# Adaptive-layernorm attention with a mixture of experts: keys loaded once, the mask made on the chip, and the opening reordered

**Profile.** One profiled execution on the slowest core, in us unless ns is written; L12 is line 12 of the kernel. 1 busy time (PEld: TensorE's weight loads), 2 busy tenths in 40 slices (PEclk: granted clock), 3 DMA queues, 4 the chain that ended last, 5 costly groups with the idle time before them and its releaser, 6 DMA issues.

```text
span 118.2 us, 2099 instructions; the slowest of 8 cores (114.7 to 118.2 us)
## 1 busy us (share of the span) xinstructions
PE 96.8 (82%) x459; PEld 76.8 (65%) x459; DVE 84.5 (72%) x218; ACT 67.4 (57%) x138; POOL 49.9 (42%) x48
## 2 busy tenths in 40 slices
PE   0006893889999999959899998999997999999680
PEld 0006772257669789939688885778885888888470
DVE  0257779942475289775409999999837999989992
ACT  0334653183338949343179967392959898989000
POOL 5200589759999999000000075000003627096600
PEclk9999999999999999995557999999999999999999
DMA  1999930550434450000000000001894000000002
GB/s 27 208 261 314 329 139 3 175 177 3 144 93 143 161 177 0 8 0 0 0 0 0 0 0 3 8 0 40 188 310 178 0 0 6 0 0 6 0 0 89
DMA packets 4076, 9.42 MB, mean 80 GB/s; under 512 B 600, under 2 KB 1112, under 8 KB 4064
## 3 DMA queue, kind: packets, MB, share of 16 engines
q1 hardware_dynamic: 3472, 8.41, 23.2%
q0 software_dynamic: 160, 0.52, 1.5%
q10 hardware_dynamic: 432, 0.36, 1.3%
HBM read 9.01 MB, written 0.28 MB: 79 GB/s over the span
## 4 chain that ended last, share of the span: by engine, by line
PE 56%; DVE 16%; issue 11%; DMA 7%; ACT 5%; SPq 1%; DVEq 1%; ACTq 0%
PE bank L383 14%; PE bank L385 12%; PE bank L384 12%; PE bank L469 8%; DMA xn<-keys 7%; PE bank L378 5%; DVE ln_work L792 4%; DVE a_lo L921 4%; PE bank L485 2%; ACT probs L679 2%; PE bank L506 2%; DVE xn L936 1%; DVE pick L881 1%; SPq L279 1%; ACT xn L615 1%
## 5 line engine op out<-in xcount | busy, mean ns | idle before, releaser
L921 DVE TENSOR_TENSOR a_lo<-probs,a_hi 128x512 fp32r<-128x512 f32 x36 | 28.4, 818 | 0.3
L679 ACT ACTIVATE probs<-bank,cols_sb 128x512 f32<-128x512 f32 x36 | 24.1, 689 | 7.3 <-PE bank L385 4.8
L362 POOL TENSOR_TENSOR xn<-xn 128x512 f32<-128x512 f32 x6 | 10.9, 1824 | 26.1 <-DVE xn L936 25.8
L345 POOL TENSOR_TENSOR w_lo<-raw,w_hi 128x1024 fp32r<-128x1024 f32 x9 | 21.3, 2364 | 1.3
L343 POOL CAST w_hi<-raw 128x1024 fp32r<-128x1024 f32 x9 | 9.6, 1070 | 21.6 <-PE bank L385 21.5
L383 PE MATMUL bank<-a_hi,w_hi 128*128 128x512 f32 (+1 forms) x40 | 15.3, 382 | 2.5 <-DVE a_lo L921 1.6
L383 PE MATMUL bank<-h_hi,w_hi 128*128 128x512 f32 (+1 forms) x40 | 16.7, 417 | 0.3 <-ACT probs L679 0.3
L384 PE MATMUL bank<-h_lo,w_hi 128*128 128x512 f32 (+1 forms) x40 | 16.2, 404 | 0.0
L385 PE MATMUL bank<-h_hi,w_lo 128*128 128x512 f32 (+1 forms) x40 | 16.2, 404 | 0.0
L913 DVE CAST a_hi<-probs 128x512 fp32r<-128x512 f32 x18 | 11.2, 625 | 6.6 <-ACT probs L679 6.6
L384 PE MATMUL bank<-a_lo,w_hi 128*128 128x512 f32 (+1 forms) x40 | 14.8, 370 | 0.0
(11 more groups left out here) (119 smaller groups left out, 159.2 us busy)
## 6 DMA issues: line engine op xcount, KB each, us to landing
raw<-experts SPq DMA_DIRECT2D x9, 512.0 KB, 3.9
probsT<-route_scratch SPq DMA_DIRECT2D x8, 256.0 KB, 7.4
xn<-keys SPq DMA_DIRECT2D x4, 256.0 KB, 6.4
wmod_sb<-wmod POOLq DMA_DIRECT2D x1, 256.0 KB, 8.0
x_own<-own SPq DMA_DIRECT2D x1, 256.0 KB, 9.6
mask_sb<-mask POOLq DMA_DIRECT2D x1, 256.0 KB, 8.7
out<-xT SPq DMA_DIRECT2D x2, 128.0 KB, 1.8
wqkv_sb<-wqkv ACTq DMA_DIRECT2D x1, 192.0 KB, 7.3
```

Source lines behind the costliest of these rows:

```text
L345: nc.gpsimd.tensor_tensor(w_lo[:, s % SPLIT, :], raw[:, s % RAW, :], w_hi[:, s % SPLIT, :].bitcast(F32), ALU.subtract).then_inc(w_ready, 1)
L362: nc.gpsimd.tensor_tensor(acc[:, :], acc[:, :], yw[:, u % 2, :], ALU.add).then_inc(acc_ready, 1)
L679: nc.scalar.activation(a_sb[:, u % 2, at], bank[UP_BANK[f]][:, :], ACT.Gelu, bias=cols_sb[:, COL_BU + u * FC + f:COL_BU + u * FC + f + 1]) ...
L921: nc.vector.tensor_tensor(a_lo[:, u % 2, at], a_sb[:, u % 2, at], a_hi[:, u % 2, at].bitcast(F32), ALU.subtract).then_inc(a_lo_done, 1)
```

**Old kernel.**

| | before |
|---|---|
| time, median of 3 runs (lowest to highest) | 119.21 us (118.61 to 120.9) |
| profiled execution, span of its slowest core | 118.2 us |
| spans of the 8 cores in it | 114.7 to 118.2 us |
| busy, share of the span: PE, DVE, ACT, POOL | 82%, 72%, 57%, 42% |
| chain that ended last: PE, DVE, issue, DMA, ACT | 56%, 16%, 11%, 7%, 5% |
| keys, 4 loads of 256 KB, issue to landing | 6.4 us |
| own tiles, 256 KB; mask, 256 KB, issue to landing | 9.6 us; 8.7 us |
| TensorE's share of the slices from 0 to 8.9 us | 0 |

**Reference program.**

```python
mod = (silu(c) @ wmod)                      # six rows: sa, ca, ga, sb, cb, gb
ga, gb = sign(ga) * max(|ga|, 0.25), sign(gb) * max(|gb|, 0.25)
h = layernorm(x) * (1 + ca) + sa
scores = (h @ Wq) @ (h @ Wk).T / sqrt(128)  # causal
x = x + ga * (softmax(scores) @ (h @ Wv))
h = layernorm(x) * (1 + cb) + sb
w = top2 of sigmoid(h @ gate_w.T + gate_bias), normalised
experts = sum_e w_e * (gelu(h @ Wu_e.T + bu_e) @ Wd_e.T + bd_e)
shared = 0.1 * (gelu(h @ sWu.T + sbu) @ sWd.T + sbd)
x = x + gb * (experts + shared)
```

**Modification.** The keys go to a buffer `x_in` and stay there; the normalised ones go to `xn`. The residual takes its own tiles from `x_in` rather than from a load of their own. The causal mask is no longer loaded: GpSimd makes a triangle (`before`), and VectorE adds the diagonal to it from four columns that come with `cols`. The second load of modulation weights moves from GpSimd's queue to ScalarE's, behind the others. ScalarE runs one Exp on a constant early. Of the four tiles of a key block ScalarE normalises two, GpSimd one and VectorE one; GpSimd's four stand ahead of its gates and splits. The three tables of steps are rewritten at their beginning.

```diff
-ON_ACT = 3
+ON_ACT, ON_POOL = slice(0, 2), 2
+ON_DVE = 3
 TENSOR_STEPS = """
-    mods_mm:0 mods_mm:1 score_w_mm:0 xT_mm:0 mask_mm:0 shift_mm:0 xT_mm:1 ga_mm:0 q_mm:0 q_mm:1 row_mm:0
-    mask_mm:2 s_mm:0 xT_mm:2 s_mm:1 xT_mm:3 pT_mm:0 s_mm:2 q_mm:2 q_mm:3 pv_mm:0 s_mm:3 s_mm:4 pT_mm:1 s_mm:5
+    mods_mm:0 score_w_mm:0 shift_mm:0 xT_mm:0 q_mm:0 mask_mm:0 xT_mm:1 mods_mm:1 s_mm:0 q_mm:1 mask_mm:2 s_mm:1
+    xT_mm:2 ga_mm:0 s_mm:2 pT_mm:0 xT_mm:3 row_mm:0 q_mm:2 s_mm:3 pv_mm:0 s_mm:4 q_mm:3 pT_mm:1 s_mm:5
 SCALAR_STEPS = """
-    silu_exp:0 guess:0 guess:1 norm_act:0 mods_out:0 norm_act:1 guess:2 xT_out:0 guess:3 xT_out:1 norm_act:2
-    norm_act:3 exp:0 xT_out:2 xT_out:3 pT_out:0 oT:0 exp:1 exp:2 pT_out:1 pT_out:2 exp:3 exp:4 exp:5 pT_out:3
+    silu_exp:0 guess:0 norm_act:0 guess:1 xT_out:0 norm_act:1 guess:2 xT_out:1 guess:3 norm_act:2 mods_out:0
+    norm_act:3 exp:0 xT_out:2 xT_out:3 pT_out:0 exp:1 exp:2 oT:0 pT_out:1 pT_out:2 exp:3 exp:4 exp:5 pT_out:3
 VECTOR_STEPS = """
-    stats:0 stats:1 stats:2 silu:0 stats:3 stats:4 moments:0 stats:5 stats:6 stats:7 silu:1 newton1:0 newton2:0
-    stats:8 stats:9 newton3:0 silu:2 stats:10 moments:1 stats:11 shift:0 stats:12 mods:0 newton1:1 stats:13
-    newton2:1 newton3:1 shift:1 norm_dve:0 stats:14 moments:2 score_w:0 norm_dve:1 stats:15 moments:3 newton1:2
-    q_bias:0 newton2:2 newton1:3 newton3:2 newton2:3 shift:2 value_g:0 q_out:0 newton3:3 q_out:1 shift:3
-    norm_dve:2 norm_dve:3 max:0 row:0 max:1 q_out:2 row_sum:0 max:2 neg_max:1 row_sum:1 max:3 max:4 q_out:3
-    row_inv:0 max:5 max:6 neg_max:2 row_inv:1 x1:0 stats2:0 max:7 moments2:0 max:8 max:9 x1:1 neg_max:3 stats2:1
+    stats:0 stats:1 silu:0 stats:2 silu:1 stats:3 silu:2 moments:0 stats:4 stats:5 newton1:0 newton2:0 stats:6
+    newton3:0 shift:0 stats:7 norm_dve:0 moments:1 mods:0 stats:8 score_w:0 newton1:1 newton2:1 stats:9 newton3:1
+    q_bias:0 shift:1 norm_dve:1 stats:10 stats:11 moments:2 mask:0 stats:12 stats:13 newton1:2 newton2:2 q_out:0
+    newton3:2 shift:2 norm_dve:2 stats:14 stats:15 moments:3 max:0 newton1:3 q_out:1 newton2:3 newton3:3 shift:3
+    norm_dve:3 value_g:0 max:1 row:0 max:2 neg_max:1 row_sum:0 q_out:2 row_inv:0 q_out:3 max:3 row_sum:1 max:4
+    max:5 max:6 neg_max:2 row_inv:1 x1:0 stats2:0 max:7 moments2:0 max:8 max:9 x1:1 neg_max:3 stats2:1
@@ sync
-                sync.dma_start(xn[:, group_cols(g)], keys[g]).then_inc(keys_in[g], 16)
-            sync.dma_start(x_own[:, :], own).then_inc(own_in, 16)
+                sync.dma_start(x_in[:, group_cols(g)], keys[g]).then_inc(keys_in[g], 16)
@@ gpsimd
-            pool.dma_start(wmod_sb[:, wmod_cols(2, 4)], wmod[:, wmod_cols(2, 4)]).then_inc(wmod_in[1], 16)
+            chained(nc.gpsimd.memset(before[:, :], 0.0))
+            nc.gpsimd.affine_select(out=before[:, :], in_=before[:, :], compare_op=ALU.is_gt, fill=MASKED, base=0,
+                                    pattern=[[-1, P]], channel_multiplier=1).then_inc(ident_ready, 1)
...
-            pool.dma_start(mask_sb[:, :], mask).then_inc(mask_in, 16)
-            pool.wait_ge(mask_in, 16)
-            nc.gpsimd.tensor_copy(mask_r[:, :], mask_sb[:, :]).then_inc(mask_ready, 1)
+            def normalise(g):
+                pool.wait_ge(rstd_ready, g + 1)
+                at = group_cols(g, 1, ON_POOL)
+                nc.gpsimd.tensor_scalar(xn[:, at], x_in[:, at], moments[:, g, ON_POOL, 0:1],
+                                        ln_work[:, g, RSTD, ON_POOL:ON_POOL + 1], ALU.subtract,
+                                        ALU.mult).then_inc(xn_pool, 1)
+
+            for g in range(GROUPS):
+                normalise(g)
...
-            pool.wait_ge(own_in, 16)
+            for g in range(GROUPS):
+                pool.wait_ge(keys_in[g], 16)
             pool.wait_ge(row_ready, 1)
-            x_own_tiles = x_own[:, :].rearrange("p (n d) -> p n d", d=P)
-            nc.gpsimd.tensor_tensor(x_own_tiles, x_own_tiles, shift_row[:, :].unsqueeze(1).broadcast_to([P, TILES, P]),
+            nc.gpsimd.tensor_tensor(x_own[:, :].rearrange("p (g d) -> p g d", d=P),
+                                    x_in[:, :].rearrange("p (g k) -> p g k", k=GROUP)[:, :, 0:P], shift_row[:, :].unsqueeze(1).broadcast_to([P, TILES, P]),
                                     ALU.add).then_inc(residual_ready, 1)
@@ tensor
+                pe.wait_ge(xn_pool, g + 1)
                 pe.wait_ge(xn_dve, g + 1)
                 pe.wait_ge(xn_act, g + 1)
...
-                    pe.wait_ge(mask_ready, 2)
+                    pe.wait_ge(mask_ready, 1 + SHARE)
@@ scalar
             act.dma_start(wqkv_sb[:, :], wqkv).then_inc(wqkv_in, 16)
+            act.dma_start(wmod_sb[:, wmod_cols(2, 4)], wmod[:, wmod_cols(2, 4)]).then_inc(wmod_in[1], 16)
+
+            act.wait_ge(ident_ready, 1)
+            nc.scalar.activation(table[:, :], eps[:, :], ACT.Exp)
@@ vector
+            def mask_tile(r):
+                nc.vector.scalar_tensor_tensor(out=mask_r[:, tile_cols(r)], in0=ident[:, :],
+                                               scalar=cols_sb[:, COL_DIAG + r:COL_DIAG + r + 1], in1=before[:, :],
+                                               op0=ALU.mult, op1=ALU.add).then_inc(mask_ready, 1)
```

More of the change, by code:

```diff
@@ L91, with adaln_attention_moe @@
 WEIGHED = ((), (), (0,), (), (), (1, 2), (3, 4), (5,), (6,))
-def adaln_attention_moe(nc, keys, own, mask, cols, wqkv, wmod, experts, out):
+def adaln_attention_moe(nc, keys, cols, wqkv, wmod, experts, out):
     D = P
@@ L125, in adaln_attention_moe @@
     COL_GATE_B, COL_C = COL_GATE + E, COL_GATE + 2 * E
+    COL_DIAG = COL_C + 1
     NCOLS = cols.shape[1]
@@ L145, in adaln_attention_moe @@
         eps = sb("eps", [P, 1])
-        mask_sb = sb("mask_sb", [P, GROUP])
+        before = sb("before", [P, P])
+        table = sb("table", [P, 1])
         mask_r = sb("mask_r", [P, GROUP], F32R)
@@ L164, in adaln_attention_moe @@
         shift_row = sb("shift_row", [P, P])
+        x_in = sb("x_in", [P, GROUPS * GROUP])
         x_own = sb("x_own", [P, OWN])
@@ L217, in adaln_attention_moe @@
         keys_in = [sem(f"keys_in{g}") for g in range(GROUPS)]
-        own_in, mask_in, cols_in, wqkv_in = sem("own_in"), sem("mask_in"), sem("cols_in"), sem("wqkv_in")
+        cols_in, wqkv_in, xn_pool = sem("cols_in"), sem("wqkv_in"), sem("xn_pool")
         wmod_in = [sem("wmod_in0"), sem("wmod_in1")]
@@ L309, in _ @@
                                     pattern=[[-1, P]], channel_multiplier=1).then_inc(ident_ready, 1)
-            pool.dma_start(wmod_sb[:, wmod_cols(2, 4)], wmod[:, wmod_cols(2, 4)]).then_inc(wmod_in[1], 16)
+            chained(nc.gpsimd.memset(before[:, :], 0.0))
+            nc.gpsimd.affine_select(out=before[:, :], in_=before[:, :], compare_op=ALU.is_gt, fill=MASKED, base=0,
+                                    pattern=[[-1, P]], channel_multiplier=1).then_inc(ident_ready, 1)
             nc.gpsimd.iota(down_count[:, :], pattern=[[-1, E]], base=E, channel_multiplier=0,
                            allow_small_or_imprecise_dtypes=True).then_inc(ident_ready, 1)
-            pool.wait_ge(ident_ready, 2)
+            pool.wait_ge(ident_ready, 3)
             nc.gpsimd.tensor_copy(ident_r[:, :], ident[:, :]).then_inc(mask_ready, 1)
-            pool.dma_start(mask_sb[:, :], mask).then_inc(mask_in, 16)
-            pool.wait_ge(mask_in, 16)
-            nc.gpsimd.tensor_copy(mask_r[:, :], mask_sb[:, :]).then_inc(mask_ready, 1)
+            def normalise(g):
[6 more added lines that the diff above has]
+                normalise(g)
             def gates():
@@ L436, in x_T @@
                 if g == 0:
-                    pe.wait_ge(ident_ready, 2)
+                    pe.wait_ge(ident_ready, 3)
+                pe.wait_ge(xn_pool, g + 1)
                 pe.wait_ge(xn_dve, g + 1)
@@ L612, in normalise @@
                 act.wait_ge(rstd_ready, g + 1)
-                for t in range(ON_ACT):
+                for t in range(TPG)[ON_ACT]:
                     at = group_cols(g, 1, t)
-                    last = nc.scalar.activation(xn[:, at], xn[:, at], ACT.Identity, bias=ln_work[:, g, SHIFT, t:t + 1],
+                    last = nc.scalar.activation(xn[:, at], x_in[:, at], ACT.Identity, bias=ln_work[:, g, SHIFT, t:t + 1],
                                                 scale=ln_work[:, g, RSTD, t:t + 1])
@@ L808, in normalise_keys @@
                 wait_own("newton", g, 3)
[L809 to L812, removed]
+                at = group_cols(g, 1, ON_DVE)
+                normalise(g, ON_DVE, xn[:, at], x_in[:, at]).then_inc(xn_dve, 1)
+            def mask_tile(r):
+                nc.vector.scalar_tensor_tensor(out=mask_r[:, tile_cols(r)], in0=ident[:, :],
+                                               scalar=cols_sb[:, COL_DIAG + r:COL_DIAG + r + 1], in1=before[:, :],
+                                               op0=ALU.mult, op1=ALU.add).then_inc(mask_ready, 1)
             def normalise_tile(p):
@@ L860, in attended @@
```

(21 more changed lines are left out.)

**Effect.** Change in run time: +5.9%.

The changed kernel takes 125.84 us (median of 4 runs, 125.76 to 126.54) and the kernel before 119.26 us (118.61 to 120.9) in the same job: a ratio of 1.0589, 95% interval 1.0404 to 1.0773. It is slower by 6.6 us. Some runs of any kernel here fall into a slower state, so ratios and intervals are of the other runs alone, while medians are of all.

What follows compares the result with a forecast made beforehand. Up to about 24 us the kernel was taken as bound by small dependent VectorE steps, not TensorE. Sum: 119.2 - 7 (earlier transposes) + 1.7 (later splits, slower GpSimd share) = 113.9 us, range 110.5 to 117.2 us.

Steps and rivals of the forecast that it cites:

- the two stalls of 2.28 and 2.19 us: Opening's layernorm chain on VectorE: two tiny steps, usually 0.15 us, looked blocked by GpSimd splits; about 4.2 us off the path.
- the table load of 1.28 us: Opening, silu path: the table load of 1.28 us was to leave this path.
- the third block's transposes would start near 17 us: Opening on TensorE: transposes of the third key block were to start near 17 us instead of 24.02 us, 7 us earlier.
- The term of 7 us: Opening: the gain subtracted from 119.2 us for the third key block's transposes starting 7 us earlier.
- most of that gain would travel on to the end: After the third block's transposes: TensorE is close to full, so most of the 7 us should travel on.
- The 1.7 us: Given back: gates and splits some 3 us later, hitting second layernorm steps, and GpSimd's slower normalising; 1.7 us in all.
- the clock would cost the same: TensorE's clock: near 0.66 of full from 50 to 60 us, or the same amount lost elsewhere.
- The strongest way to the other side: Behind the attention: delayed splits stall VectorE two or three more times, widening the low clock; ends at about 120.5 us.

**Why the prediction was wrong.**

The forecast was 113.9 us with 82% for faster by over 2%; the kernel takes 125.84 us, against 119.26 us before.

**The main cause** is that the change moves GpSimd's eight weight splits later (the first starts at 25.02 us instead of 16.09 us, the last ends at 54.1 us instead of 47.1 us), so that the last two run beside the layernorm behind the attention. There each split holds up a VectorE step of 0.16 to 0.35 us for 2.1 to 2.2 us, and TensorE waits for that chain. With the two last of these splits held back until the layernorm was done, and all else as changed, the kernel took 121.66 us: 4.2 us came back of the 6.6. Not all of these 4.2 us need be the change's own, for the kernel before has one such stall too (2.14 us), and the same hold there gave no clear result (117.64 to 120.62 us). By the marks in the traces the stretch with the layernorm, from the last exponential to the first expert product, grew by 3.5 us. And in the kernel before, making the splits wait for the last of the first layernorms, and nothing else, brought the last exponential forward by 5.0 us (median of the cores) and won nothing: seven steps of the second layernorm then took 10.32 us on the slowest core and the time was 119.61 us against 119.16 us.

**The rest** is 2.1 us up to the last exponential and about 1 us behind the first expert product (medians of the cores). In the opening GpSimd's share of the normalising stands in a queue ahead of the gates and splits, so they all wait for the fourth block's layernorm at 20.9 us, and TensorE waits 1.2 to 2.1 us for the gates. With ScalarE taking that share the changed kernel took 122.08 us, and with that and the two splits held back 119.11 us, which is the time of the kernel before. The new order around the fourth score makes TensorE wait 0.67 us for the queries and the fourth exponential late; undoing it on top of the held splits gave 1.0 us. The 1 us behind the first expert product goes with stretches of a granted clock of 0.81 on six of the eight cores; no run separates it.

Point by point:

- That the two stalls of 2.28 and 2.19 us at 17 to 23 us come from splits and would go was right: the same step takes 0.16 us. The mechanism of this step was right.
- That the table load of 1.28 us would leave the silu path was right: silu starts at 4.46 us instead of 6.15 us.
- That the third block's transposes would start near 17 us was wrong; they start at 21.98 us. The estimate followed VectorE's chain alone. VectorE started its part of that block at 15.5 us and ScalarE was done at 18.2 us, but in TensorE's order the transposes stand behind two scores, and the second of these needs a query projection that VectorE copies only after a maximum for which it waits 2.62 us. The first score takes 2.05 us here. The term of 7 us came out at 2 us (24.02 us before).
- That most of that gain would travel on to the end was wrong, and this step failed outright. The last exponential is not earlier but 2.1 us later in the median, and the second layernorm behind it adds the 3.5 us.
- The 1.7 us put down for later splits and GpSimd's slower share were mis-sized. The delay of the splits was put at some 3 us and is 8.9 us for the first and 7.0 us for the end of the last. The queue was taken into account, but not that its last normalisation ends at 22.0 us. Without the normalisations the first split still starts only at 22.45 us, as the second part of the modulation, which the forecast did not look at, comes later (ready at 18.11 us instead of 12.75 us in the changed kernel). Holding back the last two splits alone gave a net 4.2 us.
- That the clock would cost the same was wrong in its amount: the mean granted clock of the eight cores is 0.885 to 0.958 in the changed kernel and 0.930 to 0.995 in the kernel before. These are windows of the changed kernel's opening (core 1) with TensorE's busy time first and the granted clock third from the end:

```profile
20.00:25.00 5.00, 2.59 (x9) 1.45 (x9) 1.16 (x8) 2.11 (x5) 2.92 (x11) 0.99 0.00 0
25.00:30.00 5.00, 3.88 (x14) 2.57 (x13) 2.78 (x7) 1.12 (x3) 4.69 (x4) 0.67 0.06 14
30.00:35.00 5.00, 4.33 (x14) 2.87 (x13) 0.48 (x2) 1.67 (x5) 4.86 (x4) 0.67 0.59 199
```

  TensorE is busy for 2.59 of 5 us and then granted a mean of 0.67, a mix of its levels of 2.4 and 1.2 GHz, for 10 us. The kernel before reads 1.00 from 20 to 30 us on its slowest core, but that cannot be set against it, as its matmuls there run at half rate all the same: four transposes take 1.06 us, as they do in the low stretch of the changed kernel, and 0.60 us later on.

```profile
27.46 1.06 PE L378 MATMUL bank<-ident,probs 128*128 128x128 f32 x4
```

```profile
27.25 1.06 PE L391 MATMUL bank<-ident,xn 128*128 128x128 f32 x4
...
35.42 0.60 PE L391 MATMUL bank<-ident,probs 128*128 128x128 f32 x4
```

  The first row is of the kernel before (core 2), the others are of the changed kernel (core 1). What the changed kernel has over it is the low stretch from 31.7 to 35.2 us. In the step from the third to the fourth exponential such a stretch is worth 1.7 to 1.9 us: the two cores without it take 6.7 us, the six with it 8.4 to 8.6 us. At the end this is not seen: with the last two splits held back three cores had no low stretch in the opening and ended at 119.1 to 119.2 us, amid the other five (118.8 to 120.0 us); they were granted 0.51 from 55 to 65 us instead. Two cores of the kernel before dipped from 20.5 to 27.8 us and were not the longer for it (116.6 and 115.4 us, of 114.7 to 118.2 us). How much of the 6.6 us the clock is by itself no run separates.
- The strongest way to the other side was named rightly: splits that stall VectorE two or three more times behind the attention. It was put at 120.5 us, within 2% of the kernel before, and slower by over 2% got only 4%; its price was 5.3 us short, since it let the stalls take back a gain that the opening did not have. The row that should have raised it stood in the trace before: a step of 2.14 us beside the last split at 45 us showed that a split moved later would land on that same chain.

**What to carry to other kernels.**

- A background engine's long instructions can hold up another engine's 0.16 us steps for their whole length. Moving them in time can only choose which chain pays: held out of the layernorm, a split held up a step of the routing for 2.38 us. Before moving them, list every small-step chain of the program and see which of them the moved block will then overlap.
- Work put at the head of an in-order queue delays all behind it to the time of its own last wait. Here four instructions of 0.8 us kept the gates and splits back to 22.0 us, since the fourth waits for the last block; taking them out brought the first split forward by 2.6 us. Ask when the wait ends, not how long the work takes.
- A gain seen at one mark in the trace is worth what is left of it at the mark before the bound stretch. With nothing changed but the start of the splits, 5.0 us won at the last exponential were 0.5 us lost at the first expert product (medians of the cores).

**What the runs showed of the hardware that was not expected.**

- TensorE's early matmuls run at half rate while the clock column reads 1.00: one score of 128x512, two instructions, takes 2.05 us at 17.20 us in the changed kernel and at 21.15 us in the kernel before, and 1.02 us later on. In the kernel before such rows last to 28 to 30 us on three cores and to about 20 us on three others. The column is no evidence for this first stretch; the durations are.
- A normalisation of 128x128 takes 0.79 to 0.86 us on GpSimd, 0.35 us on VectorE and 0.44 us on ScalarE (two in 0.88 us). The Trainium skill, "GPSIMD Engine Reference", section "4.1 Engine selection", calls GpSimd's elementwise work with one input roughly line-rate. Here it is 2.3 times VectorE's time, and the measurement decides.
- Both instructions of a split hold up VectorE's small steps: those that meet the cast of 1.04 us near its start take 0.86 to 0.95 us, those that meet the subtraction of 2.35 us near its start 2.02 to 2.44 us, and each ends with it. A step with a single input of 128x32 waits as well (2.38 us).
